# A field-product kernel whose block-diagonal weights are loaded once and spread on the chip

## The diff under test

One DMA now brings all weights into the first 32 partitions of `w_sb`, between the two halves of tile 0 of x; `w_first` and its DMA are gone, and lots 0 and 1 read the weights from these 32 partitions. VectorE clears the other 96 partitions. ScalarE then copies each field's block from the first 32 partitions to the partitions where the block diagonal needs it, all but fields 1 to 3 at once and those three later, after lots 0 and 1 are projected. GpSimd clears what the moved blocks leave behind in the first 32 partitions, and the projections of lot 2 and of the first lot of tile 1 wait for those clears. The load no longer waits for a clear.

```diff
@@ -66,8 +66,8 @@
         ring = sb("ring", [P, RING * ROW])
         x_sb = sb("x_sb", [P, TILES * ROW])
 
+
         w_sb = sb("w_sb", [P, ROW])
-        w_first = sb("w_first", [E, GROUP * E])
         ident = sb("ident", [P, P])
         xT_first = sb("xT_first", [E, GROUP * P])
         xT = sb("xT", [P, 2 * P])
@@ -79,9 +79,10 @@
         x_head_loaded = sem("x_head_loaded")
         x_tile_loaded = sem("x_tile_loaded")
         x_loaded = [sem(f"x_loaded{t}") for t in range(TILES)]
-        w_first_loaded = sem("w_first_loaded")
+        w_loaded = sem("w_loaded")
         w_zero = sem("w_zero")
-        w_loaded = [sem(f"w_loaded{i}") for i in range(GROUP)]
+        w_moved = sem("w_moved")
+        w_cleared = sem("w_cleared")
         ident_zero = sem("ident_zero")
         ident_ready = sem("ident_ready")
         transposed = sem("transposed")
@@ -93,17 +94,15 @@
         stored = [sem(f"stored{s}") for s in range(IN_FLIGHT)]
 
         w_fields = w_sb[:, :].rearrange("e (f g) -> e f g", g=E)
+        w_rest = w_sb[:, GROUP * E:(F - F % GROUP) * E].rearrange("e (q c) -> e q c", c=GROUP * E)
 
         with nc.Block() as block:
 
             @block.sync
             def _(sp):
                 sp.dma_start(x_sb[:, 0:HEAD], x_rows[:, 0:HEAD]).then_inc(x_head_loaded, 16)
+                sp.dma_start(w_fields[0:E, :, :], w_rows).then_inc(w_loaded, 16)
                 sp.dma_start(x_sb[:, HEAD:ROW], x_rows[:, HEAD:ROW]).then_inc(x_tile_loaded, 16)
-                sp.wait_ge(w_zero, 2)
-                for i in range(GROUP):
-                    sp.dma_start(w_fields[i * E:(i + 1) * E, i:F:GROUP, :],
-                                  w_rows[:, i:F:GROUP, :]).then_inc(w_loaded[i], 16)
                 for t in range(1, TILES):
                     sp.dma_start(x_sb[:, t * ROW:(t + 1) * ROW],
                                  x_rows[:, t * ROW:(t + 1) * ROW]).then_inc(x_loaded[t], 16)
@@ -125,11 +124,16 @@
 
             @block.gpsimd
             def _(pool):
-                nc.gpsimd.memset(w_sb[:, HEAD:ROW], 0.0).then_inc(w_zero, 1)
                 nc.gpsimd.memset(ident[:, :], 0.0).then_inc(ident_zero, 1)
                 pool.wait_ge(ident_zero, 1)
                 nc.gpsimd.affine_select(out=ident[:, :], in_=ident[:, :], compare_op=ALU.not_equal, fill=1.0,
                                         base=0, pattern=[[-1, P]], channel_multiplier=1).then_inc(ident_ready, 1)
+
+                pool.wait_ge(w_moved, GROUP - 1)
+                nc.gpsimd.memset(w_rest[0:E, :, E:GROUP * E], 0.0).then_inc(w_cleared, 1)
+                pool.wait_ge(w_cleared, 1)
+                nc.gpsimd.memset(w_fields[0:E, F - 1:F, :], 0.0).then_inc(w_cleared, 1)
+                pool.wait_ge(w_cleared, 2)
                 pool.wait_ge(x_head_loaded, 16)
                 pool.wait_ge(x_tile_loaded, 16)
                 for k, f in enumerate(pool_fields):
@@ -140,10 +144,16 @@
                         in1=proj_sb[:, k * E:(k + 1) * E].rearrange("p (a g) -> p a g", a=1)
                         .to_broadcast([P, F, E]),
                         op=ALU.mult).then_inc(pool_filled, 1)
+                    if k == GROUP - 1:
+                        pool.wait_ge(w_moved, 2 * (GROUP - 1))
+                        pool.wait_ge(pool_filled, GROUP)
+                        nc.gpsimd.memset(w_fields[0:E, 1:GROUP, :], 0.0).then_inc(w_cleared, 1)
+                        pool.wait_ge(w_cleared, 3)
 
             @block.vector
             def _(dve):
-                nc.vector.memset(w_sb[:, 0:HEAD], 0.0).then_inc(w_zero, 1)
+                nc.vector.memset(w_sb[E:2 * E, :], 0.0).then_inc(w_zero, 1)
+                nc.vector.memset(w_sb[2 * E:P, :], 0.0).then_inc(w_zero, 1)
                 dve.wait_ge(x_head_loaded, 16)
                 dve.wait_ge(x_tile_loaded, 16)
                 freed = 0
@@ -170,14 +180,18 @@
 
             @block.scalar
             def _(act):
-                act.dma_start(w_first[:, :].rearrange("e (f g) -> e f g", g=E),
-                              w_rows[:, 0:GROUP, :]).then_inc(w_first_loaded, 16)
                 for n, (a, b) in enumerate(lots):
                     half = (n % 2) * 512
                     act.wait_ge(transposed, n + 1)
                     if n < HEAD_LOTS:
                         nc.scalar.copy(xT_first[:, a * P:b * P],
                                        xT_ps[0:E, half:half + (b - a) * P]).then_inc(xT_ready, 1)
+                        if n == HEAD_LOTS - 1:
+                            act.wait_ge(w_loaded, 16)
+                            act.wait_ge(w_zero, 2)
+                            for i in range(1, GROUP):
+                                nc.scalar.copy(w_fields[i * E:(i + 1) * E, GROUP + i:F:GROUP, :],
+                                               w_fields[0:E, GROUP + i:F:GROUP, :]).then_inc(w_moved, 1)
                         continue
                     if n >= HEAD_LOTS + 2:
 
@@ -185,6 +199,12 @@
                     rows = (b - a) * E
                     nc.scalar.copy(xT[0:rows, (n % 2) * P:(n % 2 + 1) * P],
                                    xT_ps[0:rows, half:half + P]).then_inc(xT_ready, 1)
+                    if n == 2 * HEAD_LOTS:
+
+                        act.wait_ge(projected, HEAD_LOTS)
+                        for i in range(1, GROUP):
+                            nc.scalar.copy(w_fields[i * E:(i + 1) * E, i:i + 1, :],
+                                           w_fields[0:E, i:i + 1, :]).then_inc(w_moved, 1)
                     if n - 1 in POOL_LOTS:
 
                         k = POOL_LOTS.index(n - 1) * GROUP * E
@@ -228,7 +248,7 @@
                         for i in range(b - a):
                             last = nc.tensor.matmul(proj_ps[:, bank + i * E:bank + (i + 1) * E],
                                                     xT_first[:, (a + i) * P:(a + i + 1) * P],
-                                                    w_first[:, (a + i) * E:(a + i + 1) * E], start=True, stop=True)
+                                                    w_sb[0:E, (a + i) * E:(a + i + 1) * E], start=True, stop=True)
                     else:
                         rows = (b - a) * E
                         f = a % F
@@ -240,13 +260,15 @@
                 pe.wait_ge(ident_ready, 1)
                 pe.wait_ge(x_head_loaded, 16)
                 transpose(0)
-                pe.wait_ge(w_first_loaded, 16)
+                pe.wait_ge(w_loaded, 16)
                 for n in range(len(lots)):
                     if n + 1 < len(lots):
                         transpose(n + 1)
                     if n == HEAD_LOTS:
-                        for i in range(GROUP):
-                            pe.wait_ge(w_loaded[i], 16)
+
+                        pe.wait_ge(w_cleared, 2)
+                    if lots[n][0] == F:
+                        pe.wait_ge(w_cleared, 3)
                     project(n)
```

## The computation

```python
# x: (512, 50, 32) float32, w: (50, 32, 32) float32
proj = jnp.einsum('bfe,feg->bfg', x, w)
out = proj[:, :, None, :] * x[:, None, :, :]      # (B, F, F, E)
return out.reshape(B, F * F, E)                   # (512, 2500, 32), 163.84 MB
```

## Baseline

| what | before |
|---|---|
| median of 3 runs | 394.18 us (393.9 to 395.21) |
| profiled execution, its own time | 394.33 us |
| its span | 392.5 us |
| VectorE busy | 326.6 us (83%) |
| GpSimd busy | 29.8 us (8%) |
| ScalarE busy | 16.0 us (4%) |
| TensorE matmul busy | 50.9 us (13%) |
| DMA over the span | 167.37 MB, 426 GB/s; main queue 99.1% of the 16 engines |
| DMA packets under 512 B | 2304 |
| store issues waiting for GpSimd | 11.7 us in 2 waits, the longest 6.2 us |

### Its profile

How to read it: one execution, slowest core, us unless ns; L and a number is a source line. 1 busy time by engine, 2 the same in 40 slices (tenths; PEclk the granted TensorE clock), 3 DMA queues, 4 the chain that set the end, 5 groups by cost and what they waited for, 6 DMA issues and landing times.

```text
span 392.5 us, 686 instructions
## 1 busy us (share of the span) xinstructions
PE 50.9 (13%) x165; PEld 33.3 (8%) x165; DVE 326.6 (83%) x68; ACT 16.0 (4%) x56; POOL 29.8 (8%) x15
## 2 busy tenths in 40 slices
PE   5221211101101100111001101010010000000000
PEld 4111101101001000110001001010010000000000
DVE  4999999999989898898989889898988989893000
ACT  3100000000000000000000000000000000000000
POOL 1998000000000000000000000000000000000000
PEclk9755555555555555555555555555555555555555
DMA  8999999999999999999999999999999999999996
GB/s 276 432 432 433 448 417 448 458 428 428 452 393 464 452 395 459 411 440 458 399 458 441 405 458 405 452 446 399 464 446 405 452 405 458 446 399 464 446 405 278
DMA packets 6275, 167.37 MB, mean 426 GB/s; under 512 B 2304, under 2 KB 2304, under 8 KB 2944
## 3 DMA queue, kind: packets, MB, share of 16 engines
q1 hardware_dynamic: 6128, 167.32, 99.1%
q10 hardware_dynamic: 144, 0.02, 0.0%
HBM read 3.50 MB, written 163.84 MB: 426 GB/s over the span
## 4 chain that ended last, share of the span: by engine, by line
DMA 57%; DVE 24%; issue 10%; PE 0%; DVEq 0%; SPq 0%
DMA out_dram<-ring 56%; DVE ring L163 24%; DMA x_sb<-in_r_inputs_dram 1%; PE xT_ps L210 0%; PE proj_ps L229 0%; DVEq L158 0%; SPq L116 0%
## 5 line engine op out<-in xcount | busy, mean ns | idle before, releaser
L163 DVE TENSOR_TENSOR ring<-x_sb,proj_ps 128x6400 f32<-128x6400 f32 (+3 forms) x67 | 325.9, 4926 | 30.3 <-DMA out_dram<-ring 25.9
L235 PE MATMUL proj_ps<-w_sb,xT 128*128 128x128 f32 (+1 forms) x102 | 37.6, 471 | 260.9 <-DVE ring L163 260.9
L235 PEld LDWEIGHTS proj_ps<-w_sb,xT 128*128 128x128 f32 (+1 forms) x102 | 25.5, 310 | 277.1 <-issue 276.8
L137 POOL TENSOR_TENSOR ring<-x_sb,proj_sb 128x1600 f32<-128x1600 f32 x8 | 28.4, 3592 | 7.6 <-ACT proj_sb L193 7.6
L186 ACT COPY xT<-xT_ps 128x128 f32<-128x128 f32 (+1 forms) x51 | 13.5, 265 | 281.1 <-PE xT_ps L213 281.1
L213 PE MATMUL xT_ps<-ident,x_sb 128*128 128x128 f32 (+1 forms) x51 | 21.6, 423 | 0.0
L213 PEld LDWEIGHTS xT_ps<-ident,x_sb 128*128 128x128 f32 (+1 forms) x51 | 11.2, 220 | 0.5
L229 PE MATMUL proj_ps<-w_first,xT_first 32*128 32x32 f32 x8 | 2.1, 401 | 0.0
L229 PEld LDWEIGHTS proj_ps<-w_first,xT_first 32*128 32x128 f32 x8 | 1.8, 318 | 0.6 <-ACT xT_first L179 0.4
L210 PE MATMUL xT_ps<-ident,x_sb 128*32 128x128 f32 x4 | 1.0, 409 | 4.4 <-DMA x_sb<-in_r_inputs_dram 4.4
L146 DVE MEMSET w_sb<- 128x800 f32 x1 | 0.7, 725 | 1.0 <-PEq L263 1.0
## 6 DMA issues: line engine op xcount, KB each, us to landing
out_dram<-ring SPq DMA_DIRECT2D x19, 7200.0 KB, 35.6
out_dram<-ring SPq DMA_DIRECT2D x1, 6400.0 KB, 27.1
out_dram<-ring SPq DMA_DIRECT2D x1, 5600.0 KB, 18.8
out_dram<-ring SPq DMA_DIRECT2D x3, 1600.0 KB, 9.1
out_dram<-ring SPq DMA_DIRECT2D x1, 4000.0 KB, 13.2
x_sb<-in_r_inputs_dram SPq DMA_DIRECT2D x3, 800.0 KB, 7.4
out_dram<-ring SPq DMA_DIRECT2D x1, 2400.0 KB, 9.7
x_sb<-in_r_inputs_dram SPq DMA_DIRECT2D x2, 400.0 KB, 4.0
```

Source lines behind the costliest of these rows:

```text
L137: nc.gpsimd.tensor_tensor(out=ring[:, f * ROW:(f + 1) * ROW].rearrange("p (j e) -> p j e", e=E), in0=x_sb[:, 0:ROW].rearrange("p (j e) -> ...
L163: nc.vector.tensor_tensor(out=ring[:, slot * ROW:(slot + fields) * ROW].rearrange("p (i j e) -> p i j e", i=fields, e=E), in0=x_sb[:, x_co ...
L235: last = nc.tensor.matmul(proj_ps[:, bank:bank + rows], xT[0:rows, (n % 2) * P:(n % 2 + 1) * P], w_sb[0:rows, f * E:f * E + rows], start=T ...
```

## Expected

The prediction took the output stores to bound the kernel. Of up to 2 us lost ahead of the fourth store it counted 1.2 us, with almost nothing for VectorE's later start, and forecast 395.4 us, from 393.9 to 397.0.

## Timing with the edit

The edit hardly moved the run time (+0.47%).

| | before | after |
|---|---|---|
| median | 394.38 us (393.9 to 395.48, 5 runs) | 396.15 us (395.81 to 396.62, 5 runs) |
| ratio | | 1.0047, 95% interval 1.0032 to 1.0061: slower, by half a percent |
| span of the profiled execution | 392.5 us | 394.6 us |

What follows compares the result with a forecast made beforehand.

Steps and rivals of the forecast that it cites:

- The output stores bound the kernel: Whole kernel: DMA engines busy in nearly every slice from the third microsecond at about 426 GB/s.
- time is lost only where a store reaches an empty queue: DMA queues: such a loss can happen only at the start; later stores have a backlog.
- VectorE begins about 0.8 us later: Kernel start: VectorE, which began at 6.08, waits for the second half of tile 0, landing 0.75 us later.
- that alone costs almost nothing: First stores: they follow VectorE's later start, but the loads keep the queues full until about 11.8 us.
- Lot 2's matmul moves to 10.1 us: Lot 2's projection: waits behind three ScalarE moves and GpSimd clears, moving from 7.96 to about 10.1 us.
- GpSimd's start to 12.0: GpSimd's first fields: three more small moves precede the copy it waits for; start about 12.0 in place of 9.80.
- The fourth store leaves 2.1 us later: Fourth store: GpSimd's fourth field is ready at about 26.3 in place of 24.1; the store had left at 24.43.
- the queues run dry at about 25.1: Queues ahead of the fourth store: seven stored fields, 5.7 MB, last 13.3 us behind the loads.
- up to 2 us are lost: Gap ahead of the fourth store: the most time the empty queues could cost, up to 2 us.
- uneven engines hide part: Gap ahead of the fourth store: unevenness among engines hides part of the loss of up to 2 us.
- 1.2 us are counted: Gap ahead of the fourth store: the loss entered in the forecast, 1.2 us.
- The rival: Fourth store's gap: the third store's transfer, 18.12 to 27.83, still covers it; not slower, 394.2 us; same 0.43, faster 0.07.

## Looking back

### Why the prediction was right

The main cause of the slowdown is that GpSimd starts 2.67 us later (12.47 instead of 9.80 us). It makes four of the five fields of the fourth store, so that store leaves at 27.09 instead of 24.43 us, and the DMA queues, which bound the kernel, stand empty ahead of it: 0 GB/s from 26 to 27 us, where the kernel before moved 518 (282 and 435 on average from 24 to 28 us). A delay of GpSimd's start alone, put into the kernel before with its loads untouched, gave 396.13 us; the changed kernel takes 396.15 and the kernel before 394.38. The prediction named this chain and forecast 395.4 us, slower. The mechanism was right; the sizes were less so, and two of them came out by luck, as said below.

- *"The output stores bound the kernel; time is lost only where a store reaches an empty queue, at the start."* Right. The changed kernel moved 0.90 MB less in its first 28 us, worth 2.1 us at the rate of the steady part, and the spans differ by 2.1 us; from 70 to 340 us both ran at 433 to 434 GB/s. The Trainium skill, "DMA: Bandwidth & Descriptors", section "Where 436 GB/s comes from", puts the ceiling of the fabric at 435 GB/s; the trace agrees. The same section of the Trainium skill says that for transfers between HBM and SBUF a limit of about 358 GB/s on the HBM side binds; these stores to HBM at 433 to 434 GB/s don't show that.
- *VectorE begins about 0.8 us later, and that alone costs almost nothing.* Both parts were mis-sized. VectorE began 1.29 us later in the profile: TensorE's first transpose came 0.30 us later (4.66 instead of 4.36), and its transposes of lot 1 then waited for the weights (from 5.03 to 5.84 us it stood waiting for their DMA). The later second half of x, from which the prediction had its 0.8 us, released VectorE only in another run of the same loads, in which the weights came sooner; VectorE began at 7.40 there as well. And with VectorE put off by 1.41 us alone the kernel before took 395.02 us, 0.8 us more: covering the first store was not enough, since the third store, too, follows VectorE and found the queues drained (365 instead of 453 GB/s between 16 and 20 us). It is luck that this error did no harm: beside GpSimd's delay, which costs 1.9 us alone, VectorE's adds only 0.1.
- *Lot 2's matmul moves to 10.1 us, GpSimd's start to 12.0.* The matmul came at 9.97, GpSimd at 12.47. That 10.1 is so near is luck: the terms that the prediction lists (a start 0.8 us later, three moves of 0.47 us, a clear of 1.1 us and a tiny one) lead from the end of lot 1's copy at 5.88 to about 9.3, not 10.1, and the copy itself came 1.29 us later. The clear, too, has 1056 columns and not 1152; it took 0.97 us. From 10.1 to 12.0 stands no more than the 1.84 us that lay between the two in the kernel before, so the three small moves, though named, got no time; they took 0.70 us. The delay of 2.67 us splits by the timeline: 1.29 us by which lot 1's copy already came later (6.70 instead of 5.41), 0.72 us more until lot 2's matmul, behind the three large moves (1.52 us) and the clears, and the remaining 0.66 us, about what the three small moves take. With these three put behind the copy that GpSimd waits for, the changed kernel took 395.48 us, 0.67 less, though part of that may be weights that landed sooner.
- *The fourth store leaves 2.1 us later, the queues run dry at about 25.1, up to 2 us are lost, uneven engines hide part, 1.2 us are counted.* By its own terms the store leaves at 26.5, which is 1.4 us and not 2 behind 25.1. The store left 2.66 us later, and the measured loss is 1.8 us. Two terms were too small: the delay, and the share of it that counts. With GpSimd put off by 2.4 us alone, 1.9 us came out as time, so the kernel before had only about half a microsecond of cover there (2.4 less 1.9), where the forecast leaves 0.9 (2.1 less 1.2). In that run the queues ran dry before 25.1: 269 GB/s from 24 to 25 us, 58 and 19 in the two behind it.
- *The rival, that the third store's transfer covers the gap.* It did not. Between 26 and 27 us nothing of it was left to move in the changed kernel, as the 0 GB/s show; and with GpSimd alone late the third store landed at 27.70, after the fourth had left at 26.84, while the DMA share was 0.05. What covers the gap is another store: with field 7 stored by itself the changed kernel took 394.55 us, while the kernel before did not gain by the same split (394.38 beside 394.17). The Trainium skill, "Perfetto Trace Analysis", section "DMA Optimizations", says that splitting DMAs may let some start sooner, and the whole end sooner where the DMA engines are generally idle. Here they are busy nearly throughout, and the split helped where they stood empty ahead of the fourth store, and not where they didn't.
- The two delays overlap. VectorE's alone costs 0.8 us, GpSimd's alone 1.9, both 2.0: a gap ahead of the third store lets the queues run dry later, and shortens the gap ahead of the fourth. Between 25 and 27 us the queues moved 58 and 19 GB/s with GpSimd alone late, and 307 and 0 with both late. Both delays with the old loads give 396.19 us, so no cost of the single weight DMA beyond the starts that it puts off is clear of noise.

### What to carry to other kernels

Where the stores bound a kernel, compare for each early store the time at which it can leave with the time at which the queue in front of it runs dry, and trace back the slowest engine that fills it; a few small copies on an engine that is 5% busy can stand in that line. Bytes missing in the first stretch, divided by the steady rate, give the loss to about half a microsecond: 2.1 us for the changed kernel, whose span grew by 2.1, and 0.8 for VectorE's delay alone, whose span grew by 0.5. The chain that ended last can miss the cause: it named VectorE when GpSimd alone was late, so test a suspected start by delaying it alone, and cover a late engine by storing what the others have finished.

### What the runs showed of the hardware

One DMA of all weights (1600 runs of 128 bytes) landed 4.6, 3.9 and 4.1 us after its issue in three profiles of kernels that load alike. GpSimd's start behind it moves with it: 12.47 us with 4.6, 11.71 with 3.9.

TensorE's granted clock averaged about 0.52 in some executions of the kernel before and 1.0, its level of 2.4 GHz, in others. In the profiled one it fell to 0.50, its level of 1.2 GHz, between 15 and 16 us, after TensorE had been busy for 0.57 us since 12. The lower level cost no time: of 38 executions of the kernel before, 19 at about 0.52 averaged 394.14 us and 19 at 1.0 averaged 394.34. Nor were the float32 transposes slower: a copy that waits for one began 0.46 us after it at 0.50 (61.05 and 61.51 us in the kernel before) and at 1.0 (62.34 and 62.80 in the changed kernel).
